# A two-layer mixer kernel: x1 and output kept transposed, the nine-tap projection as three half-length products

## The chip, the cores and the metric

The kernel runs on one core of one Trainium2 chip. The metric is device time in microseconds (us), the median of repeated runs; a profiled execution gives the trace. The engines are TensorE (PE, its weight loads PEld), VectorE (DVE), ScalarE (ACT), GpSimd (POOL) and SyncE (SP), which issues the transfers.

## The reference

The input x has shape 64 x 32 x 512: 64 batches, 32 channels, 512 features. Two layers are applied, each x = x + FFN(COND(x)). Cut to what matters:

```python
# layer 0: a 32x32 channel mix per batch, from a softmax over 8 kernels
att  = softmax(gelu(gelu(cond @ W0 + b0) @ W1 + b1) @ W2 + b2)       # 64 x 8
c0   = einsum('boi,bih->boh', att . weight, x) + (att @ bias_k)[:, :, None]
# FFN 0: dense 512x512 product plus low-rank experts (8 experts, rank 16, top 2 kept)
x1   = x + c0 @ base_w.T + base_b + 2 * sum_e w_e (c0 @ A_e.T) @ B_e.T
# layer 1: grouped 9-tap convolution along the features, 4 groups of 8 channels
c1   = conv1d(x1, weight, taps=9, padding=4, groups=4) + ctx + fside
# FFN 1: experts only (4 experts, rank 16, top 2 kept), with a router
out  = x1 + sum_e g_e (c1 @ A1_e.T) @ B1_e.T * 4
```

c1 is needed only through its product with 68 columns (4 x 16 expert rows and 4 router rows). So the kernel first projects x1 with nine shifted copies of these 68 columns ("z", nine taps) and then applies the tap weights across channels.

## The kernel before, in words

2048 tokens (batch, channel) make 16 tiles of 128 tokens, in G = 4 groups of TG = 4 tiles; 512 features are DC = 4 chunks of 128. Products that need more precision than one pass of fp32r gives are made from a high and a low part ("hi", "lo"): ScalarE copies to hi, another engine subtracts to get lo, and TensorE does three products (hi*hi, hi*lo, lo*hi; lines 872, 874, 876, the helper `hi_lo`).

Each engine has its own hand-written instruction order, held together by semaphores. A loop pass `i` does layer 0 for group `i` and layer 1 for group `p = i - 1`: `phase1` has, for each tile, the mixing product `mix` (line 941), four transposes of x1 (`transpose_x1`, line 881), the projection `project_x1` (24 products, 340 columns for taps 0 to 4 and 272 for taps 5 to 8) and the expert logits (line 985); `phase2` has the dense product `base`, the experts, the tap products, and the routing (`gates`, on VectorE). x1 is [tokens, features], so it must be transposed to be projected. GpSimd only adds x and a bias to the tile `xb` (lines 434, 436) and makes `pj_ctx` (line 442). ScalarE makes all hi parts and VectorE all lo parts.

Ahead of the loop, group 0 runs layer 0 alone while 46 transposes (line 811) turn the weights on TensorE, and the nine shifted copies of the 68 columns go through HBM and back (`a1_rows`, `pj_h`, `pj_l`). Behind it, group 3 runs layer 1 alone, with `keep_busy` products (line 818) that fill waits.

Of the kernel before, what the change touches and what calls it, by code (L numbers as in the profile page):

```python
# [10 lines left out]


def two_layer_mixer(nc: bass.Bass, x, cond, fside, W0, b0, W1, b1, W2, b2, mix_w, mix_b,
                    gate_w, base_w, base_b, lora_A, lora_B, conv_w, ctx_w, router_w, A1, B1, out):
    P = 128
    NB, C, D = x.shape
    TT = NB * C // P
    BT = P // C
    TG = 4
    G = TT // TG
    DC = D // P
    CD = cond.shape[1]  # L40
    K0 = W2.shape[1]
    E0, R, _ = lora_A.shape
    ER0 = E0 * R
    LG = ER0 + E0
    E1 = router_w.shape[0]
    ER1 = E1 * R
    PJ = ER1 + E1
    CI, TAPS = conv_w.shape[1:]
    PAD = TAPS // 2
    TA = 5  # L50
    TB = TAPS - TA
    SCALE0 = 32.0 / 16.0
    SCALE1 = 16.0 / 16.0 ** 0.5
    assert ER0 == P and 2 * ER1 == P and TA * PJ <= 512 and TG * PJ <= 512 and D == 512

    x_h = x.rearrange("(g t b) c d -> g t (b c) d", g=G, b=BT)
    out_h = out.rearrange("(g t b) c d -> g t (b c) d", g=G, b=BT)

    with ExitStack() as ctx:  # L59
# [6 lines left out]

# [4 lines left out]
        same_group = sb("same_group", [P, P // CI])  # L71

        x1 = sb("x1", [P, TG, D])
        x1p = sb("x1p", [P, TG, D])
        outb = sb("outb", [P, TG, D])

        cond_s = sb("cond_s", [NB, CD])
        w0_s = sb("w0_s", [P, P])
        w1_s = sb("w1_s", [P, P])
        w2_s = sb("w2_s", [P, K0])  # L80
        b0_s = sb("b0_s", [P, 1])
        b1_s = sb("b1_s", [P, 1])
        b2_s = sb("b2_s", [1, K0])
        mixw_s = x1[0:K0, 0:C * C // D, :].rearrange("k t d -> k (t d)")
        mixb_s = sb("mixb_s", [K0, BT, C])
        base_s = sb("base_s", [P, DC, D])
        baseb_s = sb("baseb_s", [P, D])
        la_s = sb("la_s", [P, D])
        gw_s = sb("gw_s", [E0, D])

        lb_in = x1p[:, 0, :].rearrange("p (e o) -> p e o", e=E0)
        b1e_in = x1p[:, 1, 0:E1 * DC * R].rearrange("p (e o) -> p e o", e=E1)
        lb_s = sb("lb_s", [P, DC, E0, R])
        conv_s = sb("conv_s", [P, CI, TAPS])
        ctxw_s = sb("ctxw_s", [P, CD])
        fside_s = sb("fside_s", [P, 1])
        a1_s = sb("a1_s", [PJ, D])
        b1e_s = sb("b1e_s", [P, DC, 2, E1, R])
        warm = sb("warm", [P, 1])

        condT = sb("condT", [P, NB])
        ctxwT = sb("ctxwT", [P, P])
# [5 lines left out]
        att_r = sb("att_r", [NB, 1])  # L108


        att3 = sb("att3", [NB, 3, 32])
        att3T = sb("att3T", [P, NB], F32R)
        attT = sb("attT", [K0, NB])
        mixT = sb("mixT", [P, TT, P])
        mixbias = sb("mixbias", [P, TT])
        ctxbias = sb("ctxbias", [P, TT])
        lgT = sb("lgT", [P, DC, LG])
        lg_c = sb("lg_c", [P, LG])
        lg_sum = sb("lg_sum", [P, LG])
# [25 lines left out]
        xb = sb("xb", [P, TG, D])
        c0f = sb("c0f", [P, TG, D])
        c0h = sb("c0h", [P, TG, D], F32R)
        c0l = sb("c0l", [P, TG, D], F32R)
        lgs = sb("lgs", [P, TG, LG])
        lw = sb("lw", [P, TG, ER0])  # L150
        lwTh = sb("lwTh", [P, TG * P], F32R)
        lwTl = sb("lwTl", [P, TG * P], F32R)
        x1Th = sb("x1Th", [P, 2, D], F32R)
        x1Tl = sb("x1Tl", [P, 2, D], F32R)
        zh = sb("zh", [P, TG, TAPS, PJ], F32R)
        zl = sb("zl", [P, TG, TAPS, PJ], F32R)
        mixw3 = zh[:, :, :, :].rearrange("p t k e -> p (t k e)")[:, 0:C * C]
        pj_ctx = sb("pj_ctx", [P, TG, PJ])
        pj = sb("pj", [P, TG, PJ])
        mw = sb("mw", [P, TG, ER1])  # L160
        mwT = sb("mwT", [P, TG * P], F32R)

        def gate_tiles(n, e):
            return dict(top=sb(f"top{n}", [P, TG]), above=sb(f"above{n}", [P, TG, e, 2, e]),
                        eq=sb(f"eq{n}", [P, TG, e, e]), rank=sb(f"rank{n}", [P, TG, e]),
                        dif=sb(f"dif{n}", [P, TG, e]), ex=sb(f"ex{n}", [P, TG, e]),
                        kept=sb(f"kept{n}", [P, TG, e]), tot=sb(f"tot{n}", [P, TG]),
# [145 lines left out]
        def _(sp):  # L313
# [30 lines left out]
            for c in range(DC):  # L344
                sp.dma_start(base_s[:, :, c * P:(c + 1) * P],
                             base_w.rearrange("(o p) d -> p o d", p=P)[:, :, c * P:(c + 1) * P]).then_inc(in_base[c], 16)
                if c == 1:
                    load_x(0, 1)
# [746 lines left out]
```

## Time and profile before

| what | us |
|---|---|
| median of 3 runs | 204.71 (201.94 to 207.03) |
| profiled execution, its own time | 202.05 |
| profiled execution, span of the trace | 200.3 |
| TensorE busy in it | 192.7 |
| VectorE, ScalarE, GpSimd busy | 119.1, 81.4, 63.6 |

The span is from the first to the last instruction, and 1.75 us lie around it. TensorE products are pipelined: the duration of one overlaps the next, so the cost of a product is the distance between two starts and not its duration. Idle time of an engine matters only where the engine that sets the end waits for it.

### The profile page before, as it was taken

The numbers are of one execution on the slowest core, as the hardware profiler recorded it, in microseconds if no ns is written. First come the engines' busy times: TensorE is split into PE (matmuls) and PEld (weight loads), VectorE is DVE, ScalarE is ACT, GpSimd is POOL, SyncE is SP. The second block draws the span as 40 slices with busy tenths as digits, with TensorE's granted clock in tenths as the row PEclk, the third lists the DMA queues.
The fourth block names the chain that finished last, engine by engine and source line by source line (L and its number), as shares of the span: only waits on it lengthen the run. The fifth ranks groups of instructions, "written<-read, shape, count | busy, mean of one in ns | idle before, by whom it ended". The sixth has DMA issues, their size and how long they took to land.

```text
span 200.3 us, 3525 instructions
## 1 busy us (share of the span) xinstructions
PE 192.7 (96%) x1248; PEld 176.4 (88%) x1248; DVE 119.1 (59%) x264; ACT 81.4 (41%) x178; POOL 63.6 (32%) x68
## 2 busy tenths in 40 slices
PE   6988999999999999999999999999999999999992
PEld 5868987889999898899999988899998888999991
DVE  1676994845453794584355975654438945743264
ACT  2469943715566301146654011165553012254110
POOL 8504550991665510003455410006665100000000
PEclk9997999999999999999999999999999999999998
DMA  1795494131011110040112200220000000500005
GB/s 40 211 279 130 94 337 167 52 108 52 3 52 54 52 56 0 0 184 27 52 52 52 52 0 0 105 105 0 0 0 0 0 0 0 211 3 0 0 0 209
DMA packets 12161, 13.74 MB, mean 69 GB/s; under 512 B 4131, under 2 KB 6883, under 8 KB 12151
## 3 DMA queue, kind: packets, MB, share of 16 engines
q1 hardware_dynamic: 12070, 13.35, 20.9%
q0 software_dynamic: 80, 0.26, 0.5%
q8 instruction: 5, 0.08, 0.2%
q14 instruction: 6, 0.04, 0.1%
HBM read 9.13 MB, written 4.48 MB: 68 GB/s over the span
## 4 chain that ended last, share of the span: by engine, by line
PE 88%; DVE 1%; issue 1%; DVEq 0%
PE ps L872 21%; PE ps L876 20%; PE ps L874 20%; PE ps L985 8%; PE ps L941 7%; PE ps L881 4%; PE ps L818 2%; PE ps L906 2%; PE ps L905 2%; PE ps L811 1%; PE ps L1014 1%; DVE outb L761 0%; PE ps L1034 0%; PE ps L923 0%; DVEq L59 0%
## 5 line engine op out<-in xcount | busy, mean ns | idle before, releaser
L434 POOL TENSOR_TENSOR xb<-xb,xr 128x512 f32<-128x512 f32 x16 | 21.1, 1321 | 68.5 <-ACT xb L510 68.5
L872 PE MATMUL ps<-pj_h,x1Th 128*128 128x340 f32 (+1 forms) x128 | 40.1, 314 | 0.0
L876 PE MATMUL ps<-pj_h,x1Tl 128*128 128x340 f32 (+1 forms) x128 | 38.7, 302 | 0.0
L874 PE MATMUL ps<-pj_l,x1Th 128*128 128x340 f32 (+1 forms) x128 | 38.7, 302 | 0.0
L671 DVE TENSOR_TENSOR zl<-ps,zh 128x340 fp32r<-128x340 f32 (+1 forms) x32 | 15.2, 476 | 23.7 <-ACT zh L537 14.8
L872 PE MATMUL ps<-base_h,c0h 128*128 128x512 f32 x64 | 26.2, 410 | 0.1
L436 POOL TENSOR_TENSOR xb<-xb,baseb_s 128x512 f32<-128x512 f32 x16 | 25.6, 1597 | 1.3
L876 PE MATMUL ps<-base_h,c0l 128*128 128x512 f32 x64 | 25.2, 394 | 0.0
L874 PE MATMUL ps<-base_l,c0h 128*128 128x512 f32 x64 | 25.2, 394 | 0.0
L872 PEld LDWEIGHTS ps<-pj_h,x1Th 128*128 128x128 f32 x128 | 24.1, 188 | 0.2 <-DVE x L753 0.2
L874 PEld LDWEIGHTS ps<-pj_l,x1Th 128*128 128x128 f32 x128 | 24.1, 188 | 0.0
L876 PEld LDWEIGHTS ps<-pj_h,x1Tl 128*128 128x128 f32 x128 | 24.0, 188 | 0.0
L671 DVE TENSOR_TENSOR c0l<-c0f,c0h 128x512 fp32r<-128x512 f32 x16 | 12.0, 748 | 15.7 <-ACT c0h L525 15.5
L941 PE MATMUL ps<-mixT,xr 128*128 (+1 forms) x128 | 17.9, 285 | 0.9 <-ACT mixT L299 0.9
L941 PEld LDWEIGHTS ps<-mixT,xr 128*128 128x128 f32 x128 | 16.6, 200 | 1.4 <-ACT mixT L299 1.1
L985 PE MATMUL ps<-lgT,c0f 128*128 128x136 f32 x128 | 17.6, 280 | 0.1
L985 PEld LDWEIGHTS ps<-lgT,c0f 128*128 128x128 f32 x128 | 16.1, 190 | 0.4 <-issue 0.3
L753 DVE TENSOR_TENSOR x<-ps,xb 128x512 f32<-128x512 f32 x16 | 10.9, 689 | 8.5 <-PE ps L876 6.4
L876 PEld LDWEIGHTS ps<-base_h,c0l 128*128 128x128 f32 x64 | 12.0, 188 | 2.8
L872 PEld LDWEIGHTS ps<-base_h,c0h 128*128 128x128 f32 x64 | 12.1, 189 | 2.6 <-issue 0.5
L874 PEld LDWEIGHTS ps<-base_l,c0h 128*128 128x128 f32 x64 | 12.1, 189 | 2.2
L818 PE MATMUL ps<-ones_r 128*128 128x256 f32 x66 | 11.8, 330 | 1.9 <-POOL ones_r L392 1.9
(161 smaller groups left out, 350.1 us busy)
## 6 DMA issues: line engine op xcount, KB each, us to landing
xr<-in_x_dram SPq DMA_DIRECT2D x16, 256.0 KB, 2.7
out_dram<-outb SPq DMA_DIRECT2D x15, 256.0 KB, 2.1
pj_h<-a_rows SPq DMA_DIRECT2D x1, 1224.0 KB, 5.6
pj_l<-a_rows SPq DMA_DIRECT2D x1, 1224.0 KB, 8.4
base_s<-in_L_ffn_base_w_dram SPq DMA_DIRECT2D x4, 256.0 KB, 4.6
a_rows<-a1T SPq DMA_DIRECT2D x2, 136.0 KB
la_s<-in_L_ffn_lora_A_dram SPq DMA_DIRECT2D x1, 256.0 KB
x1p<-in_L_ffn_lora_B_dram SPq DMA_DIRECT2D x1, 256.0 KB, 6.6
```

The source lines that it names most:

```text
L434: nc.gpsimd.tensor_tensor(xb[:, t, :], xb[:, t, :], xr[:, t, :], ALU.add).then_inc(xb_step, 1)
L436: nc.gpsimd.tensor_tensor(xb[:, t, :], xb[:, t, :], baseb_s[:, :], ALU.add).then_inc(xb_ok, 1)
L671: return nc.vector.tensor_tensor(lo, bank, hi.bitcast(F32), ALU.subtract)
L753: nc.vector.tensor_tensor(x1[:, t, :], ps[:, y_bank[t], :], xb[:, t, :], ALU.add).then_inc(x1_ok, 1)
L818: nc.tensor.matmul(ps[:, bank, 0:2 * P], ones_r[:, :], ones_r[:, :].unsqueeze(1).to_broadcast([P, 2, P]), start=True, stop=True)
L872: nc.tensor.matmul(dst, sh, mh, start=start and c == 0, stop=False)
L874: last = nc.tensor.matmul(dst, sh, ml, start=False, stop=end and sl is None)
L876: last = nc.tensor.matmul(dst, sl, mh, start=False, stop=end)
L881: last = nc.tensor.transpose(ps[:, TP1, c * P:(c + 1) * P], x1[:, t, c * P:(c + 1) * P], ident[:, :])
L905: nc.tensor.matmul(ps[:, bank, :], mwT[:, cols], b1e_h[:, :], start=True, stop=False)
L941: last = nc.tensor.matmul(ps[:, c0_bank(t, not first), c * P:(c + 1) * P], xr[:, t, c * P:(c + 1) * P], mixT[:, bass.ds(TG * i + t, 1), :] ...
L985: last = nc.tensor.matmul(ps[:, PR, 0:LG], c0f[:, t, c * P:(c + 1) * P], lgT[:, c, :], start=c == 0, stop=c == DC - 1)
```

## The change

It is close to a new kernel; every engine's order is rewritten and the loop is unrolled.

- The inputs are laid out on the host: all weights arrive transposed, the shifted columns arrive as `az`, and x comes twice, as before and transposed (`xT`). The 46 weight transposes and the trip through HBM are gone.
- y = base + experts comes out as [features, tokens] (weights are stationary, 512 tokens stream). x1, `outb` and `out` stay transposed, so the x1 transposes (64) are gone. Features are ordered so that chunks 0 and 2 hold the even and 1 and 3 the odd ones.
- The nine taps are split into five even and four odd ones. With even features E, odd features O and weights a (even), z (odd): S = (E + O) z, U = E (a - z), V = O (a' - z'). Even taps are S + U, odd taps S + V. S and U have 340 columns, V has 272, each over half the features: 18 products for each tile instead of 24.
- The biases of layer 0 are added with a small product (`bias_bank`) instead of `bias_term` on ScalarE.
- The mixing matrices are made by a broadcast product, a sum and a placement (`mix_product`, `mix_sum`, `mix_place`) instead of 8 products and block copies: group 0 on VectorE, groups 1 to 3 on GpSimd with the sum on VectorE.
- GpSimd now makes most lo parts (base, taps, c0 in the loop, z, x1), and E + O of the first pair.

The diff, cut to what the prediction speaks of. TensorE:

```diff
-            def transpose_x1(t):
-                for c in range(DC):
-                    last = nc.tensor.transpose(ps[:, TP1, c * P:(c + 1) * P], x1[:, t, c * P:(c + 1) * P], ident[:, :])
-                last.then_inc(x1T_mm, 1)
...
+            def s_product(p, t):
+                pe.wait_ge(xs0_lo, p + 1)
+                pe.wait_ge(xs1_lo, p + 1)
...
+                hi_lo(ps[:, ring(t, "S"), 0:NE], [(xsh[:, h, cols(t)], xsl[:, h, cols(t)]) for h in range(2)],
+                      [(sw_h[:, h, :], sw_l[:, h, :]) for h in range(2)]).then_inc(s_mm, 1)
+
+            def u_product(p, t):
+                if t == 0:
+                    pe.wait_ge(x1_lo, DC * p + 3)
...
+            def v_product(p, t):
+                if t == 0:
+                    pe.wait_ge(x1_lo, DC * (p + 1))
...
+            for i in range(1, G):
+                p = i - 1
+                mix(i, 0)
+                mix(i, 1)
+                project(p, 0)
...
+                taps(p)
+                experts0(i, 0)
+                experts0(i, 1)
+                base(i, 2)
+                experts0(i, 2)
+                turn_mw(p)
+                base(i, 3)
                 for c in range(DC):
...
+                    experts1(p, c)
+                experts0(i, 3)
+            p = G - 1
+            for t in range(TG):
+                project(p, t)
+            pe.wait_ge(ze_ok, TG * p + 3)
+            keep_busy(2, 20)
+            taps(p)
```

`experts1` waits for both halves of `mwT_lo`. GpSimd:

```diff
+            for c in range(DC):
+                pool.wait_ge(base_hi, c + 1)
+                nc.gpsimd.tensor_tensor(base_l[:, c, :], wT_s[:, c, :], base_h[:, c, :].bitcast(F32),
+                                        ALU.subtract).then_inc(base_lo, 1)
...
+            for g in range(1, G):
+                pool.wait_ge(agg_ok, g + 1)
+                mix_product(g)
+                pool.wait_ge(mixb_mm, g + 1)
+                bias_rows(g, 0, TG * BT)
+                pool.wait_ge(agg_ok, g + 2)
+                mix_place(g)
+
+            pool.wait_ge(tap_hi, 1)
+            nc.gpsimd.tensor_tensor(tap_l[:, :, :].rearrange("p k c -> p (k c)"), tapw_s,
...
+            def phase2(i):
+                x1_low(i, 0)
+                x1_low(i, 1)
+                sums_even_odd(i)
+                x1_low(i, 2)
+                sums_low(i)
+                x1_low(i, 3)
```

`mix_product(g)` handles 1024 elements in each partition, `bias_rows` and `mix_place` 512, `tap_l` 1152, `b1_l` behind it 512, every step of `phase2` 512. ScalarE, from the loop, and VectorE, ahead of it:

```diff
+                lwT_high(i)
+                gate_exp(p, gate1, dif1_ok, ex1_ok)
+                x1_high(i, 0)
+                x1_high(i, 1)
+                sums_high(i, 0)
+                x1_high(i, 2)
+                mwT_high(p)
+                x1_high(i, 3)
+                sums_high(i, 1)
...
+            for t in range(TG):
+                c0_full(0, t)
+                dve.wait_ge(c0_hi, t + 1)
+                minus(c0l[:, :, cols(t)], c0f[:, t, :].rearrange("p (c n) -> p c n", c=DC),
+                      c0h[:, :, cols(t)]).then_inc(c0_lo, 1)
+            dve.wait_ge(prod_ok, 3)
+            mix_sum(1, slice(0, TG))
+            route0(0)
...
+            minus(lb_l[:, :], lbT_s, lb_h[:, :]).then_inc(lb_lo, 1)
+            lwT_low(0)
...
+            shifted_low(1, sw_l[:, :, :], az_s[:, 1, :, :], sw_h[:, :, :])
+            dve.wait_ge(prod_ok, 4)
+            mix_sum(2, slice(0, TG))
+            make_x1(0, 0)
+            make_x1(0, 1)
...
+            shifted_low(2, uw_l[:, :, :], ue[:, :, :], uw_h[:, :, :])
...
+            shifted_low(3, vw_l[:, :, :], ud, vw_h[:, :, :])
+            dve.wait_ge(prod_ok, 5)
+            mix_sum(3, slice(0, TG))
```

In the loop VectorE does, in this order, `c0_full` and `z_full` of the tiles, `route0(i)`, `z_full(p, 3)`, `lwT_low(i)`, `route1(p)`, `make_x1(i, 0)`, `(i, 1)`, `(i, 2)`, `mwT_low(p)`, `make_out(p, 0)`, `(p, 1)`, `make_x1(i, 3)`, `last_sums`, `make_out(p, 2)`, `last_sums_low`, `make_out(p, 3)`.

## Rows read from the trace of the kernel before

**Rows 1.** The page, busy time and share of the span by engine.

```profile
PE 192.7 (96%) x1248; PEld 176.4 (88%) x1248; DVE 119.1 (59%) x264; ACT 81.4 (41%) x178; POOL 63.6 (32%) x68
```

**Rows 2.** Stretches: start, one loop pass, tail to tap products, end. The header names columns.

```profile
core 0: us, PE busy (x) PEld busy (x) DVE busy (x) ACT busy (x) POOL busy (x), PEclk, DMA share, GB/s
0.00:44.30 44.30, 40.64 (x234) 34.70 (x235) 28.86 (x70) 24.87 (x61) 23.72 (x40) 0.96 0.53 158
...
86.63:128.90 42.27, 42.27 (x278) 39.17 (x277) 25.70 (x55) 16.14 (x33) 12.80 (x9) 1.00 0.15 50
...
171.34:189.74 18.40, 18.40 (x137) 18.23 (x136) 7.30 (x14) 7.05 (x15) 0.00 (x0) 1.00 0.11 41
189.74:200.30 10.56, 6.63 (x48) 5.86 (x47) 5.99 (x19) 0.97 (x3) 0.00 (x0) 0.91 0.27 99
```

**Rows 3.** Timeline of TensorE: start us, duration us, engine, line, operation, tiles, shapes, count.

```profile
83.63 0.40 PE L905 MATMUL ps<-b1e_h,mwT 128*128 128x512 f32 x1
83.86 0.39 PE L906 MATMUL ps<-b1e_l,mwT 128*128 128x512 f32 x1
...
86.63 1.05 PE L941 MATMUL ps<-mixT,xr 128*128 x8
87.52 0.60 PE L881 MATMUL ps<-ident,x 128*128 128x128 f32 x4
87.87 0.40 PE L872 MATMUL ps<-pj_h,x1Th 128*128 128x340 f32 x1
...
89.82 0.29 PE L872 MATMUL ps<-pj_h,x1Th 128*128 128x272 f32 x1
...
91.32 1.09 PE L985 MATMUL ps<-lgT,c0f 128*128 128x136 f32 x8
```

**Rows 4.** Groups by line and shape: count, busy us, mean ns, idle us before.

```profile
L434 POOL TENSOR_TENSOR xb<-xb,xr 128x512 f32<-128x512 f32 x16 | 21.1, 1321 | 68.5 <-ACT xb L510 68.5
...
L517 ACT ACTIVATE x1p<-x 128x512 f32<-128x512 f32 x16 | 10.0, 622 | 0.0
...
L570 ACT ACTIVATE mwT<-ps 64x256 fp32r<-64x256 f32 x8 | 3.0, 379 | 15.6 <-PE ps L1034 15.5
...
L753 DVE TENSOR_TENSOR x<-ps,xb 128x512 f32<-128x512 f32 x16 | 10.9, 689 | 8.5 <-PE ps L876 6.4 <-POOL xb L436 1.9
```

**Rows 5.** Timelines of GpSimd and VectorE over the same three microseconds.

```profile
109.54 1.48 POOL L434 TENSOR_TENSOR xb<-xb,xr 128x512 f32<-128x512 f32 x1 [2.00 <-ACT xb L510]
111.10 1.36 POOL L436 TENSOR_TENSOR xb<-xb,baseb_s 128x512 f32<-128x512 f32 x1
...
109.79 1.52 DVE L651 TENSOR_TENSOR above<-lgs 128x256 f32<-128x256 f32 x1
111.34 1.16 DVE L652 TENSOR_TENSOR dif<-lgs,top 128x32 f32<-128x32 f32 x1
```

**Rows 6.** Timeline of VectorE, routing of the first group, its ends.

```profile
28.67 0.40 DVE L650 TENSOR_TENSOR eq<-lgs 128x256 f32<-128x256 f32 x1
...
31.93 0.69 DVE L724 TENSOR_TENSOR lw<-lgs,w 128x512 f32<-128x512 f32 x1
```

**Rows 7.** Timeline of VectorE, second routing of the last group, its ends.

```profile
189.78 0.44 DVE L732 TENSOR_TENSOR pj<-ps,pj_ctx 128x272 f32<-128x272 f32 x1 [2.53 <-PE ps L876]
...
192.23 0.42 DVE L737 TENSOR_TENSOR mw<-pj,w 128x256 f32<-128x256 f32 x1
```

**Rows 8.** Timeline of TensorE: first mixing product; first tile of the first loop pass.

```profile
14.30 2.05 PE L941 MATMUL ps<-mixT,xr 128*128 128x128 f32 x8 [0.94 <-ACT mixT L299]
...
45.19 0.65 PE L881 MATMUL ps<-ident,x 128*128 128x128 f32 x4
...
49.04 1.09 PE L985 MATMUL ps<-lgT,c0f 128*128 128x136 f32 x8
```

**Rows 9.** Stretches of one microsecond, columns as in rows 2.

```profile
13.00:14.00 1.00, 0.37 (x4) 0.13 (x2) 0.93 (x6) 0.93 (x6) 0.00 (x0) 1.00 1.00 309
...
16.00:17.00 1.00, 1.00 (x6) 0.81 (x5) 0.94 (x4) 0.96 (x3) 0.00 (x0) 0.50 0.43 128
```

More of the change, by code:

```diff
@@ L85, in two_layer_mixer @@
[L85 to L96, printed above, removed]
@@ L209, in two_layer_mixer @@
[L209 to L216 removed]
+        xT_in = [sem(f"xT_in{c}") for c in range(DC)]
@@ new lines, in _ @@
+            last.then_inc(ctx_ok, 1)
+            make_x1(0, 2)
+            make_x1(0, 3)
+            last_sums(0)
+            last_sums_low(0)
+            for i in range(1, G):
+                p = i - 1
+                c0_full(i, 0)
+                c0_full(i, 1)
+                z_full(p, 0)
+                c0_full(i, 2)
+                z_full(p, 1)
+                c0_full(i, 3)
+                z_full(p, 2)
+                route0(i)
+                z_full(p, 3)
+                lwT_low(i)
+                route1(p)
+                make_x1(i, 0)
+                make_x1(i, 1)
+                make_x1(i, 2)
+                mwT_low(p)
+                make_out(p, 0)
+                make_out(p, 1)
+                make_x1(i, 3)
+                last_sums(i)
+                make_out(p, 2)
+                last_sums_low(i)
+                make_out(p, 3)
@@ L798, in _ @@
+            for t in range(TG):
+                z_full(G - 1, t)
+            route1(G - 1)
+            mwT_low(G - 1)
+            for c in range(DC):
+                make_out(G - 1, c)
         @block.tensor
         def _(pe):
-            def prep(n):
-                u = units[n]
-                for s, v in u["need"]:
-                    pe.wait_ge(s, v)
-                if u["after"]:
-                    pe.wait_ge(prep_ok, u["after"])
-                transposes(u).then_inc(prep_mm, 1)
@@ new lines, in _ @@
+            bias_bank(0, MB0, 0, P)
+            mix(0, 0)
+            pe.wait_ge(obc_ok, 2)
+            bias_bank(0, MB1, P, TOK)
+            pe.wait_ge(in_lgw, 16)
+            for t in range(1, TG):
+                mix(0, t)
+                logits(0, t - 1)
+            logits(0, TG - 1)
+            pe.wait_ge(obc_ok, 3)
+            bias_bank(1, 7, 0, TOK)
+            base(0, 0)
+            base(0, 1)
+            turn_lw(0)
+            pe.wait_ge(obc_ok, 4)
+            pe.wait_ge(c0_ok, TG)
@@ L1077 @@
+            p = G - 1
+            for t in range(TG):
+                project(p, t)
+            pe.wait_ge(ze_ok, TG * p + 3)
+            keep_busy(2, 20)
+            taps(p)
+            keep_busy(2, 28)
+            turn_mw(p)
+            keep_busy(2, 10)
+            for c in range(DC):
+                experts1(p, c)
 def kernel(**inputs):
```

1505 lines of the change are left out of this document (728 added, 777 removed).

## The prediction

> **What bounds the kernel now.** I read the page's busy times first: TensorE is busy for 192.7 of 200.3 us, and no other engine passes 60% [rows 1]. The stretches say where the rest is: a loop pass is 42.27 us with TensorE busy in all of it, and only the start (44.30 us, 40.64 busy) and the last 10.56 us have gaps [rows 2]. So in a pass a product removed is time gained, as long as no wait takes its place. I then read, in the timelines, what each product costs and who could cause such a wait. GpSimd is idle most of the time, yet one of its two-input operations on 512 elements takes 1.3 us [rows 4], twice the 0.69 of VectorE [rows 4]. And the two get in each other's way. A VectorE comparison of 256 elements took 1.52 us: it began at 109.79 and ended 0.29 us after GpSimd's operation ended at 111.02. The next one, on 32 elements, took 1.16 and ended just after GpSimd's second one (112.46) [rows 5]. I read that as: a VectorE operation with two inputs in SBUF waits for the whole GpSimd operation under way, and is served between two of them.
>
> The Trainium skill, GPSIMD Engine Reference, Specifications, says that GpSimd shares its SBUF interfaces with VectorE and contends with VectorE instructions that have two SBUF inputs. It speaks against the change, and gives no length for the wait; rows 5 do.
>
> **What the change takes from TensorE.** Starts of TensorE [rows 3]: four transposes take 87.52 to 87.87, 0.35; twelve products of 340 columns 87.87 to 89.82, 1.95; twelve of 272 columns 89.82 to 91.32, 1.50; a 512-column product 0.23; `mix` 0.89. A projected tile was 3.45 and becomes 1.95 + 1.50/2 = 2.70. A pass saves 4 x 0.75 + 4 x 0.35 + about 0.1 for a change of number format = 4.5, so TensorE would need 37.8 instead of 42.27. `base`, experts, taps, logits and `mix` keep their number and widths.
>
> **What it adds in a pass.** I follow the order from the end of the tap products (zero). VectorE sees them 0.2 later and does `route1` in 2.87 (189.78 to 192.65, [rows 7]), then `make_x1(0)` in 0.69: 3.8. ScalarE makes the hi part, 0.62: 4.4. GpSimd must now do `x1_low(0)`, `x1_low(1)` and `sums_even_odd`, 3 x 1.3: 8.3. ScalarE stands in `sums_high(0)` for that sum, and behind it in its queue are `x1_high(2)` and `mwT_high`: 0.62 + 0.62 + 2 x 0.38 [rows 4]: 10.3. VectorE's second half of `mwT_low`, taken as the same 0.4: 10.7. TensorE has until `experts1` 33 products of 0.23, two transposes and two changes of format, 7.95. So it waits 2.7 us, in each of three passes. At the start of the next pass `V` of tile 0 needs `x1_low(3)` (`make_x1(3)` is done 0.9 us into the pass, then 0.62 + 1.3): ready at 2.9, wanted at 2.75; and the first logits need `c0_full(0)`, which is behind `last_sums_low`, itself held by that `x1_low(3)`. I take 0.3 for both. A pass is then 42.27 - 4.5 + 3.0 = 40.8, that is 1.5 less. The other engines stay below: VectorE has about 23 us of work in it, ScalarE 14, and GpSimd 20 to 22 (ten operations of 512 elements at 1.3, nine of 272 or 340 at 0.7 to 0.9) instead of 12.8 [rows 2]. The bounds of the wait: zero if GpSimd needed 0.4 us for an operation; 3.3 if each took 1.5, as the one at 109.54 did with VectorE in its way [rows 5].
>
> **What it does to the start.** Fewer steps lead to the first mixing product; I put it at 10.2 instead of 14.30 [rows 8] (no transposes and no block copies, three short VectorE steps instead; an estimate, and worth a microsecond either way). From there GpSimd's queue decides. An operation of 1024 elements I take as 2 x 1.3 = 2.6 (its bounds are 1.3, if it cost no more than 512 elements, and this; 1.3 would take 4 us from the sum, with `tap_l` alike), `tap_l` of 1152 as 2.9.
> - `c0_full` and the lo part of four tiles are serial on VectorE, 0.65 + 0.62 (ScalarE) + 0.7 each: from 13.1 to 21, and 23 with the two-input lo parts held by `base_l(3)` and `mix_product(1)`.
> - `mix_sum(1)` 1.2 (0.69 for 512, doubled less its fixed part), to 24.3. It releases `mix_place(1)`, `mix_product(2)`, `bias_rows(2)`, 5.2 us of GpSimd, exactly when `route0(0)` starts. That was 3.95 (28.67 to 32.62, [rows 6]); its first three two-input steps each wait for one of these. Routed at 33. TensorE is out of work at 29 and waits 4.
> - Then VectorE does five operations, `lwT_low` among them, and `mix_sum(2)`: 37.9. TensorE goes on at 35.2 and reaches the first projection at 45.6.
> - GpSimd, released at 37.9: place 1.3, product 2.6, rows 1.3 (43.1); `uw_l` and `vw_l` squeezed between, so `mix_sum(3)` ends at 45.5; place 1.3, `tap_l` 2.9, `b1_l` 1.3 (51.0); three steps of `phase2` 3.9; ScalarE 1.1 for `sums_high(0)` and `x1_high(2)`; `x1_low(2)` 1.3: 57. Only now may `U` start, and `V` two operations later, 59.6. `V` and `S` take 0.75 + 0.95: the first tile is projected at 61.3.
>
> Before, that was at 49.2, with one `mix` less done [rows 8] (projection from 45.5, logits at 49.04 plus overlap). The lag is 61.3 - 0.9 - 49.2 = 11.2. This wait of 11 us replaces all that TensorE saves at the start. Its lower bound: if VectorE were never held, routing ends at 26, `mix_sum(2)` at 31, and the same queue gives 52 for the tile, a lag of 2.
>
> **Clock.** Before, TensorE was busy for 0.37 of the microsecond from 13, and the granted clock was 0.50, the lower level of 1.2 GHz, in the one from 16 [rows 9]; over the start its mean was 0.96, which is 44.3 x 0.04 = 1.8 us of clock lost [rows 2]. That loss I keep, since the start has such a thin stretch again; I count another 1.6 for the long wait and nothing for the 2.7 us ones, with 1.6 for each of these as the upper bound.
>
> **Tail.** It stood at 18.40 to the end of the taps [rows 2]. Now: `U` 1.0, wait for `x1_low(3)` to 2.95, `V`, `S`, three tiles of 2.7, together 12.5; 20 `keep_busy` products of 256 columns, half of 0.23 each, 2.4 (z's last lo part on GpSimd is done at 14.7 anyway), 27 tap products at 1.50/12, 3.4: 18.3. The 4 us saved go into two waits. The last 10.56 gain 0.3, as `experts1` waits for both halves.
>
> **Sum.** 200.3 + 11.2 (start) + 0.2 (rest of the first pass: -3.4 saved, +2.7 wait, +0.9 for a 512-column bias product) - 3.0 (two passes) + 0.3 + 1.6 = 210.6, and 1.75 around the span: 212.4, against 202.05 for the profiled execution. The runs shown have a median of 204.71 and reach from 201.94 to 207.03; I predict 212, some 4 to 5% slower. About 2% is what can be told from no change here.
>
> The Trainium skill, GPSIMD Engine Reference, Elementwise, gives 4497 ns for a two-input addition of 2048 elements. An estimate from it is 2.3 for 1024 elements and would make the sum about 1 us less. No run here shows it yet.
>
> **Rivals.**
> - *The GpSimd work is cheaper than its rows*: at half the price no wait of 2.7 is left and the first tile is projected at 46, a lag of -4. 200.3 - 4 - 2.5 - 8.8 + 0.3 + 1.75 = 187. It decides from about 0.85 us for 512 elements on. For it: no row has these outputs (fp32r, broadcasts of eight). Against: the 16 operations of line 434 have a mean of 1.32 [rows 4]. Chance 0.21.
> - *VectorE isn't held*: the lag is 2, 203 us. For it: rows 5 show only operations with little queued behind. Chance 0.17, no change.
> - *The clock falls at every wait and VectorE is held over several GpSimd operations in a row*: 212 + 3 x 1.6 + 2 = 219. Chance 0.12.
> - The forecast has 0.50.
>
> Faster by over 2% 0.23, within 2% 0.17, slower 0.60. The range, 197 to 219, takes in the forecast, the unheld VectorE and the worst case, 0.79.
>
> **What would show it.** In the profile after: first mixing product near 10; `mix_product` 2.6 us; a TensorE gap of about 10 us before the first `U`, put down to GpSimd's `x1_low`; a gap of 2 to 3 us before `experts1` in each pass, put down to `mwT_low`; a projected tile in 2.7; passes of 40 to 41. I am wrong if a 512-element lo part takes under 0.9 us, or if `mix_place` doesn't hold up routing.

## The result and the profile after

The changed kernel takes 219.2 us (median of 10 runs, 218.69 to 222.28) where the kernel before takes 204.7 (10 runs on the same chip, 201.82 to 207.03): a ratio of 1.076, with an interval of 1.070 to 1.082. Medians are over all runs; ratios and intervals leave out the runs that took over 1.5% more than the fastest of their kernel, so a ratio can differ a little from that of the medians. The forecast was 212, with a range from 197 to 219, so the result lies just past the range's upper end. The sign was right and, in the loop, the mechanism too, but the forecast was 7 us too low, most of it before the second pass. The profiled execution took 220.13, with a span of 218.4.

The page of the changed kernel: busy times, the granted clock in 40 slices, and the chain that ended last.

```profile
PE 186.2 (85%) x1061; PEld 163.7 (75%) x1061; DVE 113.0 (52%) x222; ACT 67.9 (31%) x149; POOL 103.3 (47%) x103
...
PEclk9999979999557999998899999999999999999999
...
PE 58%; DVE 13%; POOL 13%; ACT 6%; issue 5%; DMA 1%; DVEq 0%
```

TensorE does 187 instructions less than in [rows 1], but its share fell from 96 to 85%: it now stands still for 32 us of the span, where it had stood for under 8. GpSimd went from 63.6 to 103.3 us, under half of the span, and yet it is 13% of the chain that sets the end. That is the heart of the case: an engine that is idle half the time is late in the places that count.

The stretches that answer to [rows 2]: the start to 44.3 us, the second loop pass, the last group with its tap products (the last of them ends at 206.73, 0.2 us behind the cut at 206.50), and the end. The first figure is the stretch, the second its length, then the busy time of each engine.

```profile
0.00:44.30 44.30, 37.75 (x163) 30.46 (x164) 29.67 (x42) 17.45 (x36) 19.62 (x27) 0.96 0.45 154
106.01:147.08 41.07, 38.27 (x238) 34.42 (x237) 21.40 (x48) 13.84 (x31) 20.21 (x19) 1.00 0.21 68
188.18:206.50 18.32, 16.40 (x120) 16.12 (x119) 7.40 (x13) 6.38 (x14) 8.94 (x10) 1.00 0.14 51
206.50:218.40 11.90, 7.10 (x50) 6.20 (x49) 5.93 (x18) 0.98 (x3) 0.00 (x0) 0.99 0.24 89
```

A pass needs 38.3 us of TensorE instead of 42.27 and lasts 41.07. The other 2.8 are waits. Here are the waits, in TensorE's timeline; what stands in brackets is the idle time before the product and who ended it:

```profile
14.98 2.04 PE L801 MATMUL ps<-mixT,xr 128*128 128x128 f32 x8 [3.13 <-DVE mixT L694]
...
60.35 0.65 PE L781 MATMUL ps<-uw_h,x1Th 128*128 128x340 f32 x1 [9.85 <-POOL x1Tl L322]
...
63.27 0.60 PE L781 MATMUL ps<-vw_h,x1Th 128*128 128x272 f32 x1 [0.85 <-POOL x1Tl L322]
...
101.80 0.61 PE L935 MATMUL ps<-mwT,b_h 128*128 128x512 f32 x1 [2.64 <-DVE mwT L577]
...
144.43 0.50 PE L935 MATMUL ps<-mwT,b_h 128*128 128x512 f32 x1 [2.64 <-DVE mwT L577]
...
185.52 0.50 PE L935 MATMUL ps<-mwT,b_h 128*128 128x512 f32 x1 [2.64 <-DVE mwT L577]
...
191.19 0.39 PE L781 MATMUL ps<-vw_h,x1Th 128*128 128x272 f32 x1 [1.92 <-POOL x1Tl L322]
```

One wait of 9.85 us before the first projection, and the same wait of 2.64 in each of three passes. The releaser named for the latter is VectorE, but VectorE was not late by itself. GpSimd, ScalarE and VectorE just before 101.80:

```profile
98.10 1.29 POOL L354 TENSOR_TENSOR xs<-x1T 128x512 f32<-128x512 f32 x1
...
99.42 0.63 ACT L467 ACTIVATE xsh<-xs 128x512 fp32r<-128x512 f32 x1 [3.23 <-POOL xs L354]
99.95 0.61 ACT L463 ACTIVATE x1Th<-x1T 128x512 fp32r<-128x512 f32 x1
100.47 0.77 ACT L472 ACTIVATE mwT<-ps 64x256 fp32r<-64x256 f32 x2
...
100.87 0.88 DVE L577 TENSOR_TENSOR mwT<-ps,mwT 64x256 fp32r<-64x256 f32 x2 [3.93 <-ACT mwT L472]
```

ScalarE stands 3.23 us in `sums_high(0)` for GpSimd's E + O. The conversion of `mwT`, whose input has long been there, is queued behind it.

The first wait is made by GpSimd's queue. Its timeline from the last placement on has no gap but the one for ScalarE:

```profile
48.81 1.04 POOL L295 TENSOR_TENSOR mixT<-late,own_batch 128x512 f32<-128x512 f32 x1 [1.79 <-DVE late L580]
49.81 2.63 POOL L346 TENSOR_TENSOR tap_l<-outb,tap_h 128x1152 fp32r<-128x1152 f32 x1
52.40 1.71 POOL L350 TENSOR_TENSOR b_l<-outb,b_h 128x512 fp32r<-128x512 f32 x1
54.07 2.48 POOL L322 TENSOR_TENSOR x1Tl<-x1T,x1Th 128x512 fp32r<-128x512 f32 x2
56.51 1.26 POOL L354 TENSOR_TENSOR xs<-x1T 128x512 f32<-128x512 f32 x1
59.02 1.27 POOL L322 TENSOR_TENSOR x1Tl<-x1T,x1Th 128x512 fp32r<-128x512 f32 x1 [1.26 <-ACT x1Th L463]
```

Only `x1Tl` is wanted at that moment. `tap_l` and `b1_l`, 4.3 us in front of it, are first read by TensorE at 87.97 and 102.21, over 30 us after they are made.

### The profile page after: what moved, and what is told of

It is laid out like the page before. It is cut to its first block, busy times and chain, and to the rows that moved or that the text cites. A ratio compares the mean times of both kernels' runs of the same rounds, so it can differ in the third digit from the quotient of the medians.

```text
span 218.4 us, 2876 instructions
## 1 busy us (share of the span) xinstructions
PE 186.2 (85%) x1061; PEld 163.7 (75%) x1061; DVE 113.0 (52%) x222; ACT 67.9 (31%) x149; POOL 103.3 (47%) x103
## 4 chain that ended last, share of the span: by engine, by line
PE 58%; DVE 13%; POOL 13%; ACT 6%; issue 5%; DMA 1%; DVEq 0%
PE ps L781 13%; PE ps L782 12%; PE ps L783 12%; POOL x1Tl L322 7%; PE ps L814 6%; PE ps L774 4%; PE ps L801 3%; ACT x1Th L463 3%; DVE x1T L646 2%; POOL xs L354 2%; PE ps L935 2%; DVE mixT L694 2%; PE ps L936 2%; PE ps L939 2%; DVE mwT L577 2%
## 5 line engine op out<-in xcount | busy, mean ns | idle before, releaser
L322 POOL TENSOR_TENSOR x1Tl<-x1T,x1Th 128x512 fp32r<-128x512 f32 x16 | 20.2, 1277 | 43.7 <-ACT x1Th L463 43.7
L312 POOL TENSOR_TENSOR zl<-zf,zh 128x340 fp32r<-128x340 f32 x16 | 14.7, 918 | 25.9 <-ACT zh L447 25.8
L781 PE MATMUL ps<-c0h,base_h 128*128 128x512 f32 x64 | 26.2, 410 | 0.0
L782 PE MATMUL ps<-c0l,base_h 128*128 128x512 f32 x64 | 25.9, 405 | 0.0
L783 PE MATMUL ps<-c0h,base_l 128*128 128x512 f32 x64 | 25.8, 403 | 0.0
L801 PE MATMUL ps<-mixT,xr 128*128 128x128 f32 x128 | 19.0, 302 | 3.1 <-DVE mixT L694 3.1
L814 PE MATMUL ps<-lgw_s,c0f 128*128 128x136 f32 x128 | 19.5, 300 | 1.1 <-ACT lgs L435 1.1
L814 PEld LDWEIGHTS ps<-lgw_s,c0f 128*128 128x128 f32 x128 | 17.7, 207 | 1.8 <-DVE c0f L590 1.0
L307 POOL TENSOR_TENSOR c0l<-c0f,c0h 128x512 fp32r<-128x512 f32 x12 | 15.3, 1287 | 3.7 <-ACT c0h L428 3.7
L428 ACT ACTIVATE c0h<-c0f 128x512 fp32r<-128x512 f32 x16 | 10.0, 631 | 14.5 <-DVE c0f L590 14.2
L774 PEld LDWEIGHTS ps<-ones_r 128*128 128x128 f32 x82 | 12.7, 230 | 1.5 <-POOL ones_r L265 1.2
```

The costliest lines, as they stand in the source:

```text
L307: nc.gpsimd.tensor_tensor(c0l[:, :, cols(t)], c0f[:, t, :].rearrange("p (c n) -> p c n", c=DC), c0h[:, :, cols(t)].bitcast(F32), ALU.subtr ...
L312: nc.gpsimd.tensor_tensor(zl[:, t, 0:QE, :].rearrange("p k e -> p (k e)"), zf[:, t % 2, 0:NE], zh[:, t, 0:QE, :].bitcast(F32).rearrange("p ...
L322: nc.gpsimd.tensor_tensor(x1Tl[:, c, :], x1T[:, i % 2, c, :], x1Th[:, c, :].bitcast(F32), ALU.subtract).then_inc(x1_lo, 1)
L774: nc.tensor.matmul(ps[:, bank, 0:2 * P], ones_r[:, :], ones_r[:, :].unsqueeze(1).to_broadcast([P, 2, P]), start=True, stop=True)
L781: nc.tensor.matmul(dst, sh, mh, start=start and c == 0, stop=False)
L782: nc.tensor.matmul(dst, sh, ml, start=False, stop=False)
```

## Experiments

All of them start from the changed kernel and are timed beside the kernel before, which had medians of 204.4 to 204.8.

**1. The wait in the pass.** `mwT_high(p)` is put ahead of the sum for which ScalarE waits.

```diff
                 x1_high(i, 1)
+                mwT_high(p)
                 sums_high(i, 0)
                 x1_high(i, 2)
-                mwT_high(p)
                 x1_high(i, 3)
```

> The changed kernel (219.2 us) with one step moved in ScalarE's queue: mwT_high(p) ahead of sums_high(i, 0) and x1_high(i, 2). Theory (the queue chain): the 2.64 us wait before experts1 comes only from mwT_high standing behind a sum that GpSimd makes late; moved, mwT is ready 6.5 us after the taps and wanted at 7.95, so the wait is gone in all three passes, with the clock loss of about 1.9 us behind the first of them: passes of 38.4 us instead of 41.1, 219.2 - 7.9 - 1.9 = 209.4. Rival (the GpSimd work itself sets the pass): the wait only moves to V of tile 0 in the next pass, passes stay at 40.5 or more, and the time at 217 or more.

Measured: 210.0 us (209.71 to 210.54), ratio 1.029 (1.020 to 1.039). All three waits of 2.64 are gone; the second pass takes 38.5 (100.33 to 138.86). A small part of the wait comes back at V of the next pass, 0.52 instead of 0.17. From the third tile's `mix` to that of the next pass the first pass takes 39.6 us (66.90 to 106.50) instead of 43.7, 4.1 less, and the other two take 2.5 less each. So three of these waits, with what came behind the first, were 9 of the 14.5 us, and they came from the place of one instruction in a queue, not from the amount of work.

**2. The queue ahead of the first projection.** `tap_l` and `b1_l` are moved behind `phase2(0)`.

```diff
+            phase2(0)
             pool.wait_ge(tap_hi, 1)
             nc.gpsimd.tensor_tensor(tap_l[:, :, :]..., ALU.subtract).then_inc(tap_lo, 1)
             pool.wait_ge(b1_hi, 1)
             nc.gpsimd.tensor_tensor(b1_l[:, :], ..., ALU.subtract).then_inc(b1_lo, 1)
...
-            phase2(0)
```

> The changed kernel with tap_l and b1_l moved behind phase2(0) in GpSimd's queue (they are first needed by the tap products of the first pass). Theory (the start is set by what stands in GpSimd's queue ahead of x1_low): U of the first tile starts 2.6 + 1.7 = 4.3 us earlier, at 56 instead of 60.35, and the time falls by 4.3 to 215. Rival (x1 itself is late, from routing and make_x1): U starts as before and the time stays at 219, within 1.

Measured: 216.6 us (215.42 to 217.4), ratio 1.061 (1.050 to 1.072). The first U starts at 55.91, 4.4 us earlier, as the two operations' length says. The second pass begins 4.9 us earlier and the profiled span is 3.9 shorter (214.5). One us of the 4.9 is lost in the last group, where the granted clock was 0.83 from 180 to 190 us. The medians differ by 2.6 only, because the changed kernel's profiled execution (220.13) lies 0.9 above its median and this one (216.20) 0.4 below. The first tile's products still came at half clock (0.65 us for the first of U, 0.59 for V, as in the changed kernel).

**3. The first mixing product.** It came at 14.98, and I had put it at 10.2. The timeline shows the step, VectorE's placement of the first matrix, beside GpSimd's row of three `base_l`:

```profile
10.93 3.91 DVE L694 TENSOR_TENSOR mixT<-late,own_batch 128x128 f32<-128x128 f32 x1
...
10.99 3.69 POOL L332 TENSOR_TENSOR base_l<-x1T,base_h 128x512 fp32r<-128x512 f32 x3
```

It writes 128 elements in each partition and ends 0.16 us after the third GpSimd operation. To test it, GpSimd's `base_l` waits until VectorE has placed both parts:

```diff
+            pool.wait_ge(mix_ok, 2)
             for c in range(DC):
                 pool.wait_ge(base_hi, c + 1)
```

> The changed kernel with a wait put in: GpSimd starts the four base_l operations only when both mixing placements of group 0 are done. Theory (VectorE is held over a whole row of GpSimd operations that have no wait between them): the placement of tile 0, 3.91 us in the trace, takes 0.3, the first mixing product starts at 11.4 instead of 14.98, and the first base product, held by the serial lo parts on VectorE, about 2 us earlier; time 219.2 - 2 = 217. Rival (the placement was slow for another reason, such as its broadcast operands): it stays at 3.9 us and the time rises by the delay of base_l, to 220 or more.

Measured: 222.7 us (217.71 to 223.01). Three of the four runs took 222.7 to 223.0 and one 217.7, so there is no interval, and whether the edit is worth something in time stays open: the shortest run is near the 217 expected, the median is above the changed kernel's. The profile is of one of the long runs (222.67). The step itself did what was expected. VectorE, GpSimd and TensorE of this kernel:

```profile
11.04 0.29 DVE L695 TENSOR_TENSOR mixT<-late,own_batch 128x128 f32<-128x128 f32 x1
...
17.30 0.82 DVE L578 TENSOR_TENSOR c0l<-c0f,c0h 128x512 fp32r<-128x512 f32 x1 [2.61 <-ACT c0h L429]
18.05 0.68 DVE L591 TENSOR_TENSOR c0f<-ps,mixb 128x512 f32<-128x512 f32 x1
19.42 2.69 DVE L578 TENSOR_TENSOR c0l<-c0f,c0h 128x512 fp32r<-128x512 f32 x1 [0.70 <-ACT c0h L429]
...
16.30 1.28 POOL L333 TENSOR_TENSOR base_l<-x1T,base_h 128x512 fp32r<-128x512 f32 x1
17.53 1.73 POOL L333 TENSOR_TENSOR base_l<-x1T,base_h 128x512 fp32r<-128x512 f32 x1
...
11.89 2.08 PE L802 MATMUL ps<-mixT,xr 128*128 128x128 f32 x8
```

0.29 us instead of 3.91, and the first mixing product at 11.89. But GpSimd's row of four now stands at 13.86 and the 1024-element product behind it, so `c0l` is held instead (2.69 where 0.69 is its length alone), and TensorE ran the part that follows at a lower clock (0.76 from 20 to 30 us, 0.72 from 30 to 40). In this execution the first U came at 60.98, as late as ever: the cost was moved, not removed.

The trace also shows that a row does not always hold VectorE to its end. The `c0l` of 17.30, with two inputs in SBUF as well, took 0.82 us: it was served between the third and the fourth `base_l`, though the input of the fourth had been ready since 16.75, and the fourth became 0.4 us longer instead (1.73). The same happens in the changed kernel at 29.99 and at 43.14 (`uw_l`, 2.97 us). Why the placement was not served there and these were is not known.

**4. The row is broken up instead of moved.** Each `base_l` waits for the completion of its own predecessor; order and work stay.

```diff
                 pool.wait_ge(base_hi, c + 1)
+                if c:
+                    pool.wait_ge(base_lo, c)
                 nc.gpsimd.tensor_tensor(base_l[:, c, :], ...).then_inc(base_lo, 1)
```

> The changed kernel; each base_l operation of GpSimd now waits for the one ahead of it to have finished, as the two additions for each tile did in the kernel before. Theory (a waiting VectorE operation is served only where GpSimd's row of operations breaks at a wait for its own result): the placement of tile 0 on VectorE takes about 1.5 us instead of 3.91 and the first mixing product starts at 12.6 instead of 14.98. Rival (VectorE is simply held until GpSimd has nothing to do): it stays at 3.9. Time 217 to 222 either way.

VectorE, GpSimd and TensorE of this kernel:

```profile
11.00 1.47 DVE L696 TENSOR_TENSOR mixT<-late,own_batch 128x128 f32<-128x128 f32 x1
...
11.07 4.08 POOL L334 TENSOR_TENSOR base_l<-x1T,base_h 128x512 fp32r<-128x512 f32 x3
...
12.62 2.05 PE L803 MATMUL ps<-mixT,xr 128*128 128x128 f32 x8 [0.69 <-DVE mixT L696]
```

The three operations take 4.08 us instead of 3.69, and the placement 1.47 instead of 3.91: it is served behind the first. The first U starts at 57.82 instead of 60.35. The one run took 219.2 us, as long as the changed kernel's median; a single run has no interval. The second pass began 3.4 us earlier (102.58 instead of 106.01), but the span is only 0.9 shorter (217.5): the granted clock was 0.79 from 138 to 146 us and 0.82 from 184 to 192, and 1.00 in both in the changed kernel. Taken alone, the gain of the start hardly reached the end.

**5. The clock, long wait.** The stretches of the changed kernel around the long wait and the first of the short ones; the granted clock is the third figure from the end:

```profile
50.00:60.00 10.00, 0.50 (x5) 0.31 (x3) 2.95 (x3) 2.19 (x4) 8.74 (x6) 0.71 0.36 105
60.00:64.00 4.00, 2.80 (x9) 2.37 (x10) 2.02 (x3) 1.23 (x2) 4.00 (x5) 0.50 0.00 0
64.00:68.00 4.00, 4.00 (x18) 4.00 (x17) 0.78 (x2) 0.45 (x1) 2.29 (x2) 0.51 0.00 0
...
98.00:104.00 6.00, 3.36 (x11) 2.28 (x11) 1.81 (x4) 1.80 (x4) 3.89 (x4) 0.84 0.15 51
```

The whole first tile is projected at the lower level of 1.2 GHz. TensorE is given 84 products with unused results in the wait:

```diff
                 mix(i, 1)
+                if i == 1:
+                    pe.wait_ge(ctx_ok, 1)
+                    keep_busy(7, 84)
                 project(p, 0)
```

> The changed kernel with 84 filler products of 256 columns (0.11 us each at the upper clock level, 9.3 us) on a free bank in the 10 us wait ahead of the first projection; nothing else. Theory (the clock fell because TensorE was idle): the granted clock stays at 1.00 from 50 to 68 us instead of 0.50 from 60 to 67, the first tile takes 3.9 us instead of 6.3 (one us of it is a wait for GpSimd) and the time falls by 2.5 to 3.5, to 216. Rival (the clock fell for another reason, or the filler delays the first products): clock as before, time 219 or more.

Measured: 219.05 us (216.53 to 219.83), ratio 1.067 (1.051 to 1.083); the profiled span fell by 1.5, to 216.9. The clock was 1.00 over 50 to 60 us, 0.85 over the next four and 0.72 over the four after: with the filler the fall came later and was shallower, but it came, and the gain cannot be told from none.

**6. The clock, short waits.** Twenty such products in each wait before `experts1`.

```diff
                 base(i, 3)
+                keep_busy(DLT[0], 20)
                 for c in range(DC):
                     experts1(p, c)
```

> The changed kernel with one edit: twenty filler products of 256 columns ahead of the wait of experts1 in each pass, 20 x 0.11 = 2.2 us, which fit into the 2.64 us for which TensorE stands still there. The wait itself stays. It separates the wait's own length from what the clock adds to it. If the half clock of 102 to 105 us in the changed kernel comes from TensorE's standing still, the products behind the wait come 0.23 us apart in all three passes, the first pass is 0.9 to 1 us shorter and the time is 218.0 to 218.5. If the clock would have fallen anyway, the time stays 219.2 and half-speed rows are seen there again. In neither case does it come near the 210.0 of the kernel with mwT_high(p) put first: the wait is worth its length, three times, and the clock only the rest.

Measured: 219.16 us (218.38 to 219.35), ratio 1.079 (1.068 to 1.090). Two stretches of this kernel:

```profile
98.00:104.00 6.00, 5.73 (x37) 5.02 (x36) 2.45 (x5) 1.80 (x4) 2.94 (x3) 1.00 0.22 81
...
192.00:196.00 4.00, 4.00 (x25) 4.00 (x24) 1.33 (x4) 2.37 (x6) 2.45 (x3) 0.83 0.01 3
```

In the first pass it did what it should: full clock, and the time from the third tile's `mix` to that of the next pass was 42.17 us (67.13 to 109.30) instead of 43.71 (68.12 to 111.83). But in the last group, whose wait of 1.93 it does not touch, the clock now fell (0.83) where it had been 1.00, and gave 1.5 us back. The filled waits are worth nothing by the median. Beside experiment 1 this says that the waits are worth their length; the clock added 1.5 us in one place or another.

**7. The price of the lo parts.** GpSimd's parts of c0, x1 and E + O are made on 8 of 512 columns; this leaves most of these low parts, and most of the sum E + O of the first pair, out.

```diff
-                nc.gpsimd.tensor_tensor(x1Tl[:, c, :], x1T[:, i % 2, c, :], x1Th[:, c, :].bitcast(F32),
+                nc.gpsimd.tensor_tensor(x1Tl[:, c, 0:8], x1T[:, i % 2, c, 0:8], x1Th[:, c, 0:8].bitcast(F32),
```

> The changed kernel with GpSimd's work on c0, x1, the E + O sum and its lo part cut to 8 of 128 or 512 columns in the loop and in phase2(0) (the rest of x1Tl and xsl is zero, the rest of xs is what was there); z's lo parts, the weights' and the mixing products stay. It leaves out most of the low parts of x1. Theory (length of GpSimd's operations): no wait before experts1 and none before V; passes of 38 us instead of 41.1; U of the first tile at 56 instead of 60.35, V right behind; tail 2 us shorter up to the filler; 219.2 - 4.5 - 1 - 3 x 2.9 - 1.9 (clock) - 1.5 = 202. Rival (ScalarE's and VectorE's orders are long enough by themselves): passes at 40 or more, time at 212 or more.

Measured: 201.6 us (201.08 to 202.87), ratio 0.991 (0.985 to 0.996), no wait before `experts1`, a pass of 37.85. Even with GpSimd's loop work nearly free, the first projection stays late:

```profile
55.98 0.42 PE L783 MATMUL ps<-uw_h,x1Th 128*128 128x340 f32 x1 [4.04 <-POOL x1Tl L322]
```

This is the rival "the GpSimd work is cheaper than its rows", built for the loop alone. It is far from its 187. `base_l`, the mixing products, `tap_l` and `b1_l` stand in the start at their full price here, and the first projection comes 10 us later than the 45.60 of the kernel before. What the start would do with these cheaper too was not run.

**8. Another order, all the work done.** `mwT_high` first as in 1; `tap_l`, `b1_l`, and the mixing product, sum and placement of group 3 are moved into the first loop pass, where GpSimd has gaps. The sum gets a place of its own.

```diff
-            for g in range(1, G):
+            for g in range(1, G - 1):
                 pool.wait_ge(agg_ok, g + 1)
                 mix_product(g)
...
                 z_low(p, 1)
+                if i == 1:
+                    mix_product(G - 1)
                 c0_low(i, 3)
                 z_low(p, 2)
+                if i == 1:
+                    (tap_l and b1_l, moved)
...
                 phase2(i)
+                if i == 1:
+                    mix_place(G - 1)
```

> The changed kernel with all its work, in another order: mwT_high(p) moved as in the first experiment, and GpSimd's tap_l, b1_l, mix_product(3), mix_place(3) and bias_rows(3) moved from ahead of phase2(0) into gaps of the first pass, with mix_sum(3) on VectorE behind z_full(0, 3). Theory (what stands ahead of x1_low in GpSimd's queue costs the start 10 us): U of the first tile starts at 50 to 52 instead of 60.35, the wait ahead of it is 1 to 2 us, the granted clock stays at 1.00 there, passes are 38.5, the first one some 1 to 2 longer for the moved work; 210.0 - 9 - 2.5 (clock) = 198 to 200, under the 204.7 of the kernel before. Rival (the moved work costs the same wherever it stands): 207 or more.

Measured: 202.6 us (200.08 to 204.25), ratio 0.988 (0.973 to 1.004): 16.6 us under the changed kernel, and not to be told from the kernel before. The first U starts at 50.95 behind a wait of 0.23. V waits 2.18 more.

**9. The new order with the row broken up**, the edits of 8 and 4 together.

> All the work of the changed kernel is done. Two orders are combined: the first tile's queue of GpSimd shortened, with mwT_high(p) ahead of sums_high(i,0), as in the run e7_reorder; and each base_l waits for its predecessor's completion, as in the run e9_base_lo_apart, so that VectorE's placement takes about 1.5 us instead of 3.9. My theory: the two act at different places, so the first mixing product comes about 2.4 us earlier than in e7_reorder (near 12.6 us) and the first U product starts at about 49 us instead of 50.95; passes stay 38.5; the time is 200.5 to 201.5, against 202.6 for e7_reorder and 204.7 for the kernel before. The rival is that the clock gives it back, as it did when the placement alone was shortened: rows of half-speed products between 22 and 45 us, U still near 51, and a time of 202.5 or more.

Measured: 196.7 us (195.85 to 199.74, 6 runs), ratio 0.970 (0.962 to 0.978): 3% faster than the kernel before and 10% faster than the changed one. It gained 5.9 us over experiment 8 by the medians, and 4.5 by the runs that the ratios use (196.6 against 201.1), where 1 to 2 were expected. The first mixing product is at 12.61, as expected. TensorE of this kernel (both here and in 8 the profiled execution was the longest run):

```profile
50.84 0.40 PE L797 MATMUL ps<-uw_h,x1Th 128*128 128x340 f32 x1
...
52.30 0.40 PE L797 MATMUL ps<-vw_h,x1Th 128*128 128x272 f32 x1 [0.29 <-POOL x1Tl L323]
...
169.27 0.51 PE L797 MATMUL ps<-vw_h,x1Th 128*128 128x272 f32 x1 [1.73 <-POOL x1Tl L323]
...
170.71 0.49 PE L797 MATMUL ps<-sw_h,xsh 128*128 128x340 f32 x1
```

U starts no earlier than in 8: TensorE ran at a mean clock of 0.68 between 38 and 46 us in this execution, where in 8 it had 1.00, and in experiment 10, at full clock, U starts at 47.27. There the rival expectation holds. The gain lies behind U. Kernel 8, its V, its clock in the first tile, and its first tap product:

```profile
54.32 0.44 PE L795 MATMUL ps<-vw_h,x1Th 128*128 128x272 f32 x1 [2.18 <-POOL x1Tl L323]
...
79.42 0.36 PE L795 MATMUL ps<-zh,tap_h 128*128 128x272 f32 x1 [1.08 <-POOL zl L313]
...
54.00:60.00 6.00, 5.68 (x33) 5.68 (x34) 1.51 (x4) 2.42 (x6) 4.80 (x6) 0.72 0.05 15
```

V comes 2.0 us earlier now; with the wait of 2.18 gone the clock stays at 1.00 from 54 to 60 us (6 x 0.28 = 1.7 us); and the wait before the taps is 0.17 instead of 1.08. Together 4.6, and the second pass begins 4.5 us earlier (88.83 against 93.31), which is also the difference of the two spans (198.0 and 202.5). I take this to mean that the earlier placement moved GpSimd's queue, and that the time I had expected at U came out at V. The part of the clock in it is shown for these two executions only.

**10. The same with fillers** in the waits for the logits at the start (three each; the edit has them at two of the three waits that the expectation names, not at the first) and in the wait for V of the first and the last group (fourteen).

```diff
                 if t == 0:
+                    if p in (0, G - 1):
+                        pe.wait_ge(x1_ok, DC * (p + 1))
+                        keep_busy(ring(0, "V"), 14)
                     pe.wait_ge(x1_lo, DC * (p + 1))
```

> The kernel e8_both with filler products whose results nobody reads: three ahead of each wait of the second to fourth logits at the start, and fourteen of 256 columns ahead of the V product of the first and the last group, where TensorE waited 2.2 and 1.7 us. No work of the computation is left out. My theory: TensorE keeps its full clock through these waits; in the last group the V products and the ten S products behind them came at 0.22 and 0.28 us each in e7_reorder's trace and at 0.13 and 0.15 elsewhere, about 1.6 us in all, of which the fillers save most; with some of the half-speed stretch of the start this gives 198.5 to 200, 1.5 to 2 us under e8_both. The rival, that the clock is set by something else than TensorE's own idle time, gives the time of e8_both to within 0.3 us, with the half-speed rows still there.

Measured: 196.8 us (196.34 to 198.15, 6 runs), ratio 0.971 (0.963 to 0.978): the same as 9. The profile shows what was meant: the full clock throughout, U at 47.27 us, and V at full speed in the last group.

```profile
PEclk9999999999999999999999999999999999999998
...
PE 183.5 (94%) x1095; PEld 162.0 (83%) x1095; DVE 113.6 (58%) x222; ACT 68.4 (35%) x149; POOL 105.6 (54%) x103
...
47.27 0.43 PE L797 MATMUL ps<-uw_h,x1Th 128*128 128x340 f32 x1 [0.22 <-POOL x1Tl L323]
...
167.65 0.39 PE L797 MATMUL ps<-vw_h,x1Th 128*128 128x272 f32 x1
```

The 1.5 to 2 us expected from it did not come in the median, so the rival expectation (no more than 0.3 us) holds for the time, though its half-speed rows are not there. The other runs of 9 show why. Its profiled execution was its longest, with a span of 198.0; those of its runs that had a mean clock of 0.99 or more have spans of 194.4 to 195.2, and the one here is 194.8. So the fillers give back a clock that half of its runs had without them: they narrow the spread (1.8 us instead of 3.9) and buy nothing else.

## Why the prediction was right in the loop and too low in the start

| step | forecast | measured |
|---|---|---|
| first mixing product | 10.2 | 14.98 |
| `mix_sum(1)` ends | 24.3 | 29.6 |
| routing done | 33 | 36.2 |
| `mix_sum(2)` ends | 37.9 | 41.9 |
| `mix_sum(3)` ends | 45.5 | 48.7 |
| `b1_l` ends | 51.0 | 54.1 |
| first U, first V | 57, 59.6 | 60.35, 63.27 |
| first tile projected | 61.3 | 66.5 |
| from there to the second pass | 36.7 | 39.5 |
| wait before `experts1` | 2.7 | 2.64, 2.64, 2.64 |
| a pass | 40.8 | 41.07, 41.10 |
| last group to the end of its taps | 18.3 | 18.6 |
| the end | 10.9 | 11.7 |

**The loop was right**, in mechanism and size, but for the clock in its first pass. The wait stood behind `sums_high(0)` as the prediction's queue of ScalarE had it, each GpSimd operation took 1.26 to 1.29 us in the place of the 1.3 taken from the row of `xb` [rows 4], and experiment 1 removed the wait by the order alone. V at the start of a pass waited 0.17.

**The start had the right shape and was 3.7 us too short** without the clock (3.4 to the first U, 0.3 to V). The step that failed is "first mixing product at 10.2, worth a microsecond either way". From [rows 5] I had read that a VectorE operation with two inputs waits for the GpSimd operation under way, and applied it to routing and to `c0l`, but not to the placement, which meets GpSimd's `base_l` at 11 us. For this operation the rule was also too mild: it was not served between two of them, though others were (experiment 3). The two additions of [rows 5] could not show that, since the second waits for the first one's result (line 435). The placement was held over a row of three, 3.9 us, and experiments 3 and 4 gave 0.29 without the row and 1.47 with the row broken up. Of the 4.8 us of that product the row was 3.1 (it started at 11.89 without it). The other 1.7 are the steps ahead of the placement, which began only at 10.93: these were mis-sized too. Experiment 4 is the test of what the row did to the forecast: with it broken up, U starts 2.5 of the 3.4 us earlier. The 4.8 us were 5.3 at the end of `mix_sum(1)` and 3.2 at the end of the routing; routing was held less than forecast, in two steps instead of three:

```profile
29.99 1.26 DVE L559 TENSOR_TENSOR above<-lgs 128x256 f32<-128x256 f32 x1
31.29 2.26 DVE L560 TENSOR_TENSOR dif<-lgs,top 128x32 f32<-128x32 f32 x1
...
29.65 1.32 POOL L295 TENSOR_TENSOR mixT<-late,own_batch 128x512 f32<-128x512 f32 x1 [4.28 <-DVE late L580]
30.93 2.56 POOL L290 TENSOR_TENSOR xs<-attb_s,wrep_s 128x1024 f32<-128x1024 f32 x1
```

`above` ends 0.28 us after GpSimd's `mix_place`, though the product behind it stood ready, and `dif`, 32 elements, 0.06 after the product: each waits for one. `mix_sum(2)` ended 4.0 us late, and from `mix_sum(3)` on the queue ran as forecast, 3.1 to 3.4 us late.

**The clock was the second term that was too small.** 1.6 us were counted. The first tile's V and S ran at 1.2 GHz and took 3.2 us instead of 1.7. From there to the second pass the forecast had 36.7 us (86.63 - 49.2 as in the kernel before, less one `mix` of 0.9, and 0.2), and 39.5 were measured, 2.8 more. About 0.8 of these are the first logits, still at half clock (66.49 to 68.12, where the next ones take 0.84), and 1.5 are `experts1` at half clock, which experiment 6 gave back; 0.5 stay open. That is 4.3 us in the place of 1.6, 3.8 of them at half clock. The rival of 219 had a fall at every wait; in fact one of the three equal waits brought one (8 products of `experts1` at 0.43 us spacing, from 101.80 to 105.19), those at 144 and 185 none.

The rest is small: 0.3 in each of two passes, 0.2 in the last group, and 0.8 in the end, where `experts1` began 0.35 later, as forecast, and 3.5 instead of 2.7 us lay between the last addition and the last store's landing. Together 3.7 + (4.3 - 1.6) + 0.6 + 0.2 + 0.8 = 8.0, where 7.8 us lie between the forecast span of 210.6 and 218.4. The 0.2 are the kernel before's third pass of 42.44 us, for which the sum took 42.27 as well.

**GpSimd's longer operations.** The bound of 2.6 for 1024 elements was near: 2.79, 2.56 and 2.40 measured, and 2.63 for `tap_l` with 1152, forecast 2.9. The Trainium skill, GPSIMD Engine Reference, Elementwise, from which 2.3 had been estimated for 1024 elements, is closest to the last of these (2.40). Its Specifications section has the contention itself, without a length; the placement's 3.91, 1.47 and 0.29 us are that length here.

**The rivals.** "VectorE isn't held" and its 203 fell with the trace. "GpSimd is cheaper" fell in price (1.28 for 512 elements). Experiment 7 gives the loop's part of it, a gain of 1% with the start at its full price; the rest of that rival was not run. The third, the clock with VectorE held over rows of operations, was given 0.12 and had the time, 219. That was in part luck: the hold over a row came, but in one place, and of the three falls of the clock that it counted one came.

**Where the saved products went.** With the waits gone (experiment 10) the second and third passes are 38.5 us each instead of 42.27 and 42.44 [rows 2], 3.8 less on the average, and the first one, behind its first tile, is 1.8 less. 5.5 us of these 9.5 are in the span (194.8 against 200.3). The first tile keeps a lag of 2.4 us (V at 50.67 and 1.8 for V and S, less the extra `mix` of 0.9, against 49.2 [rows 8]), and the last group and the end take 1.6 more than before.

## What to carry to other kernels

When work is moved to a slower engine, its busy share says little: write out its queue from each release to each thing wanted, and put first what somebody waits for; here the order, with one row broken up, was worth 22 us. An instruction that waits for the slow engine must not stand in front of one that doesn't: 2.64 of the 2.8 us that TensorE stood still in a pass came from one such place in ScalarE's order. And look where a row of back-to-back GpSimd operations meets a short VectorE operation with two inputs in SBUF on a chain that matters; a wait for its own result between them can cost 0.4 us and give back 2.4.

## What the runs showed that I had not expected

- A VectorE operation with two inputs in SBUF can be held over a whole row of GpSimd operations that stand ready: 3.91 us for 128 elements a partition. It was served behind the first of them (1.47) when GpSimd waited for its own last result. It is no rule for every row, since other such operations were served between two that stood ready.
- Equal waits of 2.64 us had unlike effects on the granted clock: 0.84 for the stretch around the first, 1.00 around the second and third. When they were filled with products, the clock fell in another place (0.83 in the last group in experiment 6). None of the three fillers brought time that the medians can tell; taking the waits away did.
- The profiled span is one draw: experiment 9's profiled execution took 199.74 us where its median is 196.72. So places are compared in the traces, and times over all the runs.
